# Eight places for parts of gathered key and value rows, and one-hots of two gather stages made from digits on TensorE

### What does this kernel compute?

```python
# L1: attention
k_e = k[src] + e                       # e = edge_attr @ We
v_e = v[src] + e
alpha = einsum('ehd,ehd->eh', q[dst], k_e) / sqrt(D)
a = exp(alpha - segment_max(alpha, dst)[dst])
attn = a / segment_sum(a, dst)[dst]
out = segment_sum(attn[:, :, None] * v_e, dst)
...
# L3: gate
x_src = x[src] @ W_src + b_src
x_dst = x[dst] @ W_dst + b_dst
x_edge = concatenate([x[src], x[dst]]) @ W_edge + b_edge
gates = softmax(concatenate([x_src, x_dst, x_edge]) @ W_gate + b_gate)
out = segment_sum(gates[:, 0:1] * x_src + gates[:, 1:2] * x_dst + gates[:, 2:3] * x_edge, dst)
```

### What does the change do?

The places for gathered key and value rows of attention go from four to eight: four in `rows_flat`, two in a part of `w_flat`, two where the one-hots of VectorE were. Both stages make their one-hots from squared distances: the place of an edge's node in its block is split into two digits of base 16, and a bf16 product over six factors (squares, digits and ones) gives the squared distance of the digits, zero only where edge and node agree; ScalarE turns it into the one-hot with `Relu(1 - d)` as it copies it out of PSUM. The edges' four factors are made once, stored to `d_factor` and loaded by part by SyncE. In attention one product of 128 x 512 gives the transposed one-hot, and four products of 128 columns give the other 39 parts later, through the same bank; in the gate stage both are made at once, in two banks. In attention three unrolled turns of each stretch become four. The tail of attention keeps its one-hots as they were.

```diff
+KV_RING = 2 * PARTS
+DIGIT = 16
+FACTORS, EDGE_GIVEN = 6, 4
+EDGE_FACTORS = (64, 96)
+FACTOR_W = PARTS * U * P
...
-        step_rows = sb("step_rows", [64, STEPS], I32)
-        block_row, row0_row = (step_rows[k:k + 1, :] for k in range(2))
+        step_rows = sb("step_rows", [P, FACTOR_W // 2], I32)
+        block_row, row0_row = (step_rows[k:k + 1, 0:STEPS] for k in range(2))
...
+        factor_rows = step_rows[:].bitcast(BF16)
+        def edge_factors(k, r):
+            at = EDGE_FACTORS[k]
+            return factor_rows[at:at + FACTORS, r * U * P:(r + 1) * U * P]
+        node_rows_bf = sb("node_factors", [P, P], BF16)
+        def node_factors(k):
+            at = EDGE_FACTORS[k]
+            return node_rows_bf[at:at + FACTORS, :]
...
+        edge_digit_i = [edge_i[:, k * CHUNKS:(k + 1) * CHUNKS, :] for k in range(2)]
+        edge_factor = [part(h_flat, k * CHUNKS * P // 2, (CHUNKS, P), BF16) for k in range(EDGE_GIVEN)]
+        factors_at = EDGE_GIVEN * CHUNKS * P // 2
+        edge_digit = [part(h_flat, factors_at + k * CHUNKS * P, (CHUNKS, P)) for k in range(2)]
+        node_at = factors_at + 2 * CHUNKS * P
+        node_digit = part(h_flat, node_at, (2, P))
+        node_digit_i = part(h_flat, node_at + 2 * P, (P,), I32)
+        node_factor = part(h_flat, node_at + 3 * P, (FACTORS, P), BF16)
...
+        KV_PART = U * KV
+        assert 4 * RUN + ATT_W + 2 * KV_PART <= W_BLOCKS * D and PARTS * KV_PART <= TURN * GATE_ROW
+        kv_places = [(rows_flat, n * KV_PART) for n in range(PARTS)] + [(w_flat, 4 * RUN + ATT_W + n * KV_PART) for n in range(2)] \
+            + [(hot_flat, n * KV_PART) for n in range(2)]
+        kv_rows = [part(buffer, at, (U, KV)) for buffer, at in kv_places]
...
-        UNROLLED = 3
-        STORE_BACK, LOAD_BACK, WEIGHT_BACK, WEIGH_BACK, SUM_BACK, ADD_BACK = 3, 37, 38, 39, 40, 41
+        UNROLLED = 4
+        STORE_BACK, LOAD_BACK, WEIGHT_BACK, WEIGH_BACK, HOT_BACK, SUM_BACK, ADD_BACK = 3, 37, 38, 39, 39, 40, 41
...
+        def stretch_loop_of_two(engine, k, step):
+            turns = STRETCH_PARTS[k] // PARTS
+            first = UNROLLED if turns > UNROLLED + 1 else turns
+            for p in range(first * PARTS):
+                step(p // PARTS, p % PARTS)
+            if first < turns:
+                assert first % 2 == 0 and turns % 2 == 0
+                with engine.Fori(first // 2, turns // 2) as pair:
+                    for half in range(2):
+                        for r in range(PARTS):
+                            step(pair * 2 + half, r, pair, half)
...
         def att_load(sp, n, r):
...
-            wait(sp, sem("att_turned"), n - PARTS + 1)
+            wait(sp, sem("att_turned"), 2 * (n - PARTS + 1))
...
+            sp.dma_start(edge_factors(0, r)[0:EDGE_GIVEN, :], d_factor[:, ds(n * (U * P), U * P)]).then_inc(attr_in[r], 16)
...
         def att_sp_begin(sp):
+            sp.wait_ge(sem("factors_made"), 2)
+            sp.wait_ge(sem("factors_out"), 16 * (EDGE_GIVEN + len(EDGE_FACTORS)))
...
+            sp.dma_start(edge_factors(1, r)[0:EDGE_GIVEN, :], d_factor[:, ds(m * (U * P), U * P)]).then_inc(value_in[r], 16)
...
         def weighed(engine, of, turn, r):
...
-            engine.wait_ge(value_in[r], 16 * (turn + FIRST_PART[of] // PARTS + 1))
+            engine.wait_ge(value_in[r], 32 * (turn + FIRST_PART[of] // PARTS + 1))
...
-                r = n % PARTS
-                if n >= PARTS:
-                    pool.wait_ge(sem("kv_done"), n - PARTS + 1)
+                r = n % KV_RING
+                if n >= KV_RING:
+                    pool.wait_ge(sem("kv_done"), n - KV_RING + 1)
                 for at in range(n * U, (n + 1) * U):
-                    pool.indirect_dma_start(rows[:, r * U + at % U, 0:KV], None, tab_kv,
+                    pool.indirect_dma_start(kv_rows[r][:, at % U, :], None, tab_kv,
...
-        def hot_act(act, m, r, nth):
-            for u in range(U):
-                last = nc.scalar.activation(hot_sum[:, r * U + u, :], iota[:], ACT.Abs, bias=rel_col[:, ds(m * U + u, 1)], scale=-1.0)
-            last.then_inc(sem("hot_distance"), 1)
-            act.wait_ge(sem("hot_distance"), nth)
+        def hot_act(act, m, r):
+            wait(act, sem("win_done"), (m - PARTS + 1) * U)
             act.sem_inc(sem("turn"), 1)
-            rows_r = hot_sum[:, r * U:(r + 1) * U, :]
-            nc.scalar.activation(rows_r, rows_r, ACT.Relu, bias=1.0, scale=-1.0).then_inc(sem("hot_by_act"), 1)
+            act.wait_ge(sem("hot_turned"), m + 1)
+            nc.scalar.activation(hot_sum[:, r * U:(r + 1) * U, :], banks(1), ACT.Relu, bias=1.0, scale=-1.0).then_inc(sem("hot_by_act"), 1)
...
         def att_act(act, k):
             def copy(n, r):
-                act.wait_ge(sem("att_turned"), n + 1)
+                act.wait_ge(sem("att_turned"), 2 * n + 1)
...
-                nc.scalar.activation(hot_t[:, r % RING2], banks(1), ACT.Copy).then_inc(sem("att_copied"), 1)
+                act.wait_ge(sem("att_turned"), 2 * n + 2)
+                nc.scalar.activation(hot_t[:, r % RING2], banks(1), ACT.Relu, bias=1.0, scale=-1.0).then_inc(sem("att_copied"), 1)
...
-                    hot_act(act, m, rm, m + 1)
+                m, _, _, rm = part_of(k, i, r, HOT_BACK)
+                if summed_in_loop(k, m):
+                    hot_act(act, m, rm)
...
-                    act.wait_ge(sem("hot_distance"), TAIL_PART + (m - TAIL_PART) // 2 + 1)
+                    act.wait_ge(sem("hot_distance"), (m - TAIL_PART) // 2 + 1)
...
         def att_pe(pe, k):
-            def turn(n, whole, r):
-                pe.wait_ge(attr_in[r], 16 * U * (whole + 1))
-                pe.wait_ge(sem("hot_ready"), ATT_HOT0 + n + 1)
+            def turn(n, whole, r, hot_before):
+                pe.wait_ge(attr_in[r], 16 * (U + 1) * (whole + 1))
+                wait(pe, sem("att_copied"), 2 * n - 1)
+                for u in range(U):
+                    last = nc.tensor.transpose(banks(0)[:, u * D:(u + 1) * D], attr[:, r * U + u, :], ident[:])
+                last.then_inc(sem("att_turned"), 1)
                 wait(pe, sem("att_copied"), 2 * n)
+                if summed_in_loop(k, hot_before):
+                    pe.wait_ge(sem("hot_by_act"), hot_before + 1)
+                pe.sem_inc(sem("turn"), 1)
+                nc.tensor.matmul(banks(1), node_factors(0), edge_factors(0, r), start=True, stop=True).then_inc(sem("att_turned"), 1)
+            def hot_again(m, whole, r):
+                pe.wait_ge(value_in[r], 32 * (whole + 1))
+                pe.sem_inc(sem("turn"), 1)
+                pe.wait_ge(sem("att_copied"), 2 * (m + HOT_BACK + 1))
+                pe.sem_inc(sem("turn"), 1)
                 for u in range(U):
-                    nc.tensor.transpose(banks(0)[:, u * D:(u + 1) * D], attr[:, r * U + u, :], ident[:])
-                for u in range(U):
-                    last = nc.tensor.transpose(banks(1)[:, u * P:(u + 1) * P], hot[:, r * U + u, :], ident[:])
-                last.then_inc(sem("att_turned"), 1)
+                    last = nc.tensor.matmul(banks(1)[:, u * P:(u + 1) * P], edge_factors(1, r)[:, u * P:(u + 1) * P], node_factors(1),
+                                            start=True, stop=True)
+                last.then_inc(sem("hot_turned"), 1)
...
-                    turn(n, local + FIRST_PART[of] // PARTS, r)
+                    turn(n, local + FIRST_PART[of] // PARTS, r, part_of(k, i, r, HOT_BACK + 1)[0])
...
+                m, of, local, rm = part_of(k, i, r, HOT_BACK)
+                if summed_in_loop(k, m):
+                    hot_again(m, local + FIRST_PART[of] // PARTS, rm)
...
-            def make_hot(n, r):
-                nc.vector.tensor_tensor(hot[:, r * U:(r + 1) * U, :], iota[:].unsqueeze(1).broadcast_to((P, U, P)),
-                                        rel_col[:, ds(n * U, U)].unsqueeze(2).broadcast_to((P, U, P)),
-                                        ALU.is_equal).then_inc(sem("hot_ready"), 1)
-            def score_part(n, of, turn, r, m):
+            def score_part(n, of, turn, r, m, slot, loads):
...
-                key = rows[:, r * U:(r + 1) * U, 0:D]
+                key = kv_rows[slot][:, :, 0:D]
...
-                dve.wait_ge(rows_in[r], 16 * U * (whole + 1))
+                dve.wait_ge(rows_in[slot], 16 * U * (loads + 1))
...
-                nc.vector.tensor_tensor(values, e, rows[:, r * U:(r + 1) * U, D:KV], ALU.add)
+                nc.vector.tensor_tensor(values, e, kv_rows[slot][:, :, D:KV], ALU.add)
...
-            def step(i, r):
-                n, _, _, _ = part_of(k, i, r, 0)
-                if not isinstance(n, int) or n < ALL_PARTS:
-                    make_hot(n, r)
+            def step(i, r, pair=0, half=0):
...
-                    score_part(n, of, turn, rn, part_of(k, i, r, ADD_BACK)[0])
+                    at = n if isinstance(n, int) else FIRST_PART[k] + half * PARTS + r - 2
```

(87 more changed lines are left out.)

### Where does the old version spend its time?

How to read it: one execution, slowest core, us unless ns; L and a number is a source line. 1 busy time by engine, 2 the same in 40 slices (tenths; PEclk the granted TensorE clock), 3 DMA queues, 4 the chain that set the end, 5 groups by cost and what they waited for, 6 DMA issues and landing times.

```text
span 6825.6 us, 92124 instructions
## 1 busy us (share of the span) xinstructions
PE 4066.9 (60%) x23907; PEld 3238.2 (47%) x23908; DVE 3103.3 (45%) x9503; ACT 1333.6 (20%) x3578; POOL 2630.1 (39%) x2604
## 2 busy tenths in 40 slices
PE   0000000089999855666656666599999766666664
PEld 0000000056566655555655655466665666665563
DVE  3342332541311345566666567512313455555556
ACT  0000000110100212333333333300100222223223
POOL 6667667100000054544544543100000355555555
PEclk6555555589999977777777777799999755556555
DMA  9711111056565454555555542256455322322222
GB/s 360 274 55 37 49 49 37 0 163 190 170 192 192 128 158 148 168 155 150 175 151 149 174 140 80 88 191 192 154 190 164 83 79 80 80 78 80 80 79 68
DMA packets 537346, 892.87 MB, mean 131 GB/s; under 512 B 92522, under 2 KB 392140, under 8 KB 530910
## 3 DMA queue, kind: packets, MB, share of 16 engines
q1 hardware_dynamic: 420894, 611.37, 28.1%
q0 software_dynamic: 106912, 224.30, 12.2%
q10 hardware_dynamic: 9376, 55.32, 2.2%
HBM read 732.14 MB, written 158.57 MB: 130 GB/s over the span
## 4 chain that ended last, share of the span: by engine, by line
PE 41%; issue 21%; DVE 17%; another core or an unknown queue 13%; DVEq 3%; ACT 3%; DMA 1%; SPq 0%; ACTq 0%; POOL 0%; POOLq 0%
PE ps L819 24%; DVE work L615 4%; PE ps L1417 3%; PE ps L425 2%; PE ps L1811 2%; PE ps L1010 2%; DVE acc L1461 2%; PE ps L1404 1%; PE ps L1406 1%; PE ps L826 1%; ACT work L1779 1%; PE ps L1800 1%; DVE work L1849 1%; PE ps L1391 1%
## 5 line engine op out<-in xcount | busy, mean ns | idle before, releaser
L1289 POOL DMA_INDIRECT work<-tab_kv,src_col x832 | 856.2, 1029 | 1969.3 <-PE ps L1010 1130.9
L376 POOL DMA_INDIRECT work<-tab_gate,src_col x832 | 797.9, 959 | 1637.6 <-DMA tab_gate<-logits 1024.3
L494 POOL DMA_INDIRECT d_adj<-logits,address x782 | 775.7, 992 | 374.7 <-issue 242.6
L819 PE MATMUL ps<-hw 128*128 128x384 bf16 x5096 | 858.0, 329 | 40.0 <-DVE hw L798 32.1
L819 PE MATMUL ps<-hw,work 128*128 128x384 bf16 x5096 | 845.1, 326 | 0.0
L2106 PE MATMUL ps<-work 128*128 128x49 f32 x2 | 0.6, 418 | 1240.2 <-DVE work L2204 1240.2
L819 PEld LDWEIGHTS ps<-hw 128*128 128x128 bf16 x5096 | 501.1, 99 | 368.9 <-issue 17.1
L819 PEld LDWEIGHTS ps<-hw,work 128*128 128x128 bf16 x5096 | 498.8, 98 | 318.2
L864 DVE TENSOR_TENSOR work<-work,ps 128x128 f32 (+1 forms) x208 | 59.9, 288 | 1288.8 <-ACT work L851 1288.1
L1811 PE MATMUL ps<-logits,work 128*128 x1664 | 364.9, 342 | 461.2 <-ACT work L1779 401.5
L1811 PEld LDWEIGHTS ps<-logits,work 128*128 128x128 f32 x1664 | 347.7, 309 | 541.1 <-issue 541.1
(11 more groups left out here) (419 smaller groups left out, 6762.4 us busy)
## 6 DMA issues: line engine op xcount, KB each, us to landing
hw<-d_adj SPq DMA_DIRECT2D x104, 800.0 KB, 4.3
work<-d_adj SPq DMA_DIRECT2D x104, 800.0 KB, 4.4
d_adj<-acc SPq DMA_DIRECT2D x52, 1568.0 KB
hw<-d_adj SPq DMA_DIRECT2D x104, 768.0 KB, 4.2
work<-d_adj SPq DMA_DIRECT2D x104, 768.0 KB, 4.3
work<-attr_dram SPq DMA_DIRECT2D x832, 64.0 KB
d_value<-work SPq DMA_DIRECT2D x208, 256.0 KB
hw<-d_keys ACTq DMA_DIRECT2D x49, 1024.0 KB
```

What stands on the lines that cost most here:

```text
L376: pool.indirect_dma_start(rows[:, r * U + u, 0:width], None, table, bass.IndirectOffsetOnAxis(sources[:, at:at + 1], 0)).then_inc(rows_in[ ...
L494: pool.indirect_dma_start(d_adj, bass.IndirectOffsetOnAxis(address[:, tile:tile + 1], 0), counts[:, tile:tile + 1], None).then_inc(adj_out ...
L819: last = nc.tensor.matmul(at, adj_half[2 * s + hf][:, k, :], xs[:, b, :], start=b == 0, stop=b == BLOCKS - 1)
L1289: pool.indirect_dma_start(rows[:, r * U + at % U, 0:KV], None, tab_kv, bass.IndirectOffsetOnAxis(src_col[:, at:at + 1], 0)).then_inc(rows_ ...
```

### How long did it take before?

| | before |
|---|---|
| time, median of 3 runs | 6834.77 us (6827.17 to 6835.04) |
| time of the profiled execution | 6827.71 us |
| span of the profiled execution | 6825.6 us |
| busy: PE, PE weight load | 4066.9 us (60%), 3238.2 us (47%) |
| busy: VectorE (DVE), ScalarE (ACT), GpSimd (POOL) | 3103.3 us (45%), 1333.6 us (20%), 2630.1 us (39%) |
| gathers of the attention stage | x832, 1029 ns each |
| gathers of the gate stage | x832, 959 ns each |
| PE busy, 3200 to 3450 us (attention) | 158.08 us of 250 us, granted clock 0.77 |
| DVE busy, 3200 to 3450 us (attention) | 154.36 us of 250 us |
| PE busy, 5600 to 6000 us (gate) | 272.06 us of 400 us, granted clock 0.56 |
| DVE busy, 5600 to 6000 us (gate) | 220.35 us of 400 us |

### Faster or slower?

Change in run time: +0.21%.

| | before | after |
|---|---|---|
| median, 34 runs each beside each other | 6830.53 us | 6845.74 us |
| ratio of after to before | | 1.0021, 95% interval 1.0015 to 1.0027 |
| span of the profiled execution | 6825.6 us | 6847.1 us |
| attention: first to last addition of keys | 1671.0 us | 1646.5 us |
| gate stage: first product for logits to last product for sums | 1388.1 us | 1435.4 us |

The change made the kernel 0.2% slower. One of the 34 runs of the changed kernel took 7787.9 us at a granted clock of 0.581; the ratio leaves it out. The two stages of the change moved in opposite ways: attention became 24.5 us shorter, the gate stage 47.3 us longer, together 22.8 us, which is the difference of the spans (21.5 us) within about a microsecond. VectorE has 253 us less to do, and the time did not fall.

A forecast was written before the change was run, and what follows sets the result against it. It saw attention bound by waits with no engine full, the gate stage by PE's waits, with GpSimd the next floor. From 6835 us it took 105 (attention) and 125 (gate stage), added 10 for the start: about 6615 us, range 6400 to 6800.

The forecast's parts named there:

- 125 us in the gate stage: Gate stage: 0.6 us a part saved, from less PE work and no wait for VectorE's one-hot, against ScalarE's second copy.
- I count 0.5 us a part, 105 us: Attention: saving from removing VectorE's one-hot, 0.69 us a part, and from eight places letting gathers run on.
- the value buffers stay two and SyncE gets more: Attention: a limit on the saving, two value buffers as before and two more SyncE transfers a part; no size given.
- The releaser that the profile could not name: Attention: VectorE idles 2.9 us before the key addition, mostly on an unnamed releaser, read as a transfer of rows or stored values.
- The rival that put 6400 us on the places: Attention: if places were the main limit, 1.5 us a part less, total about 6400 us; no chance of its own.
- Four f32 transposes of 0.41 us give way to one wide and four narrow bf16 products, about 1 us less on PE: Gate stage: replacing the transposes by five bf16 products was to save PE about 1 us a part.
- PE no longer waits for VectorE's one-hot: Gate stage: PE was to be free of this wait, part of the 0.6 us a part; no size of its own.
- The start, "hidden or 10 us": Kernel start: making the digits, some tens of short operations, was to hide behind the scatter or cost 10 us.
- The forecast of the slower side: Attention waits for transfers and the shared bank, 1 us more a part; gate stage gains nothing; 7045 us; slower had chance 0.15.

### Why was the prediction wrong?

It forecast 6615 us, faster; the kernel became 0.2% slower (ratio 1.0021, 1.0015 to 1.0027). It added up two savings, 105 us in attention and 125 us in the gate stage; attention became 24.5 us shorter and the gate stage 47.3 us longer. The main cause: VectorE's compare, the work that was taken away, set the pace of neither stage as far as the runs show, and the products that replaced it made PE's side of the gate stage slower. The number that shows the second: with the gate stage alone put back the changed kernel took 6810 us, 36 us less. What shows the first: with the compare gone, but the one-hots of the sums again made by ScalarE, attention took 1684.5 us, where it took 1671.0 us with the compare; and an undisturbed part of the gate stage takes 5.6 us with it and 5.8 us without. What the prediction took for late transfers is PE's results reaching the other engines late while GpSimd gathers; this adds about 1.1 us to the mean part of the gate stage before and after the change alike (5.6 to 6.7 us, 5.8 to 6.9 us).

- **"I count 0.5 us a part, 105 us" in attention, for the removed compare and the eight places.** It was 0.12 us a part, 24.5 us, and by the run just told it went with ScalarE's work and not with the compare. The places bring nothing: with four in place of eight the changed kernel took 6845.9 us, the same. GpSimd's long wait for VectorE was read as a shortage of places, but with eight it waited as long (228 us of 600 us, 227 us before). Of the compare's 143 us, 86 us came back as idle time before the key addition, with 107 us of a wait for the store of earlier values to land that the lines of the kernel before don't have. Without gathers this wait grows to 277 us where the kernel before has 24 us: SyncE issues its transfers in order, with two more a part, and the store stands behind the next part's attributes and factors, which wait for PE. In the timeline of the changed kernel without gathers VectorE's reduction ended at 3201.35 and the store that waits for it was issued at 3205.96; in that of the kernel before without gathers it was 3204.23 and 3204.41. No run took the two transfers away alone, so this is read from the timelines. That the value buffers stay two and SyncE gets more was in the prediction, and was given no price.

- **The releaser that the profile could not name, "which I read as a transfer, rows or stored values".** This step failed for both stages. It is PE's own result, arriving late. In the gate stage ScalarE waits for PE alone and still started more than 1 us after PE's last product in 72 of 145 parts, up to 3.6 us, with "remote" as the releaser of most. With plain rows in the gate stage this wait vanished (369.5 us to none) and the stage took 1210 us instead of 1435; with gathers of unread rows beside the plain ones it came back (316.3 us, stage 1420 us). So neither late rows nor scarce places do it there, but the gathering itself. In attention plain rows took the stage of the kernel before from 1671 to 1114 us, and ScalarE's wait on "remote" before its copy of PE's transposes from 548 us to none; PE's clock rose from 0.76 to 0.94 with it, so not all of the difference is the late results. The rival that put 6400 us on the places had the wrong mechanism.

- **"Four f32 transposes of 0.41 us give way to one wide and four narrow bf16 products, about 1 us less on PE".** Nothing was saved. 0.41 us is the mean duration of one, and they overlap: the same row gives 153.6 us busy for 149 parts, 1.03 us a part for all four. The five new products run from 6002.11 to 6003.14, also 1.03 us. Multiplying a mean by a count instead of taking the busy time was the error. The wide product shows it too: it lasts 0.60 us, and the next one starts 0.40 us after it did (6011.24 and 6011.64). For one bf16 product over 128 rows at the lower clock, the Trainium skill, "TensorE: Matmul & The Clock Gate", section "Single matmul latency", gives (219 + N)/1.2 ns, by which an estimate for 512 columns is 609 ns; the trace agrees with 602 ns, for a product over six rows.

- **"PE no longer waits for VectorE's one-hot" in the gate stage.** True and worthless. Undisturbed, a part took 5.6 us before and 5.8 us after (medians, 5500 to 6500 us), and both are PE's own round at the lower clock: transposes or products 1.03 us, ScalarE's copy 0.9 to 1.1 us, logits 1.7 us, sums 2.0 us. VectorE's compare ran beside it.

- **What was not foreseen: PE's clock.** In the gate stage it was granted 0.57 before and 0.50 after, and PE's busy time went from 4.6 us a part (272.06 us for 1191 instructions, 20 a part, in 5600 to 6000 us) to 4.8 us (276.85 us for 1215, 21 a part). With the transposes put back the clock was 0.59 and the kernel 36 us faster; with the second copy given to VectorE, and the products kept, it stayed 0.50 and by the medians a third of that came back, within the noise. Without gathers the gate stage before and after the change has 0.72 against 0.50, the median product for the sums takes 276 ns against 427 ns, and the stage 960 us against 1210 us. So in this stage the clock goes with the products that replaced the transposes. Whether their six rows or their type holds it down was not tried, nor were clock and copy taken fully apart.

- **The start, "hidden or 10 us", held**: the first key addition begins at 2418.5 us, as before at 2418.6.

The forecast of the slower side, more waits for transfers and the shared bank, had one true half, the waits for the store. The shared bank costs less than what it replaced: with the sums' one-hots made from `iota` by ScalarE again, and no product repeated, the kernel took 6877 us, slower by 31 us. What the bank costs by itself was not measured.

### What carries over to other kernels?

Before pricing work taken from an engine, look at the waits that depend on one producer only: if the waiting engine starts microseconds after that producer's last recorded work, with a releaser that the profile can't name, work taken from the waiting engine does not shorten them. Try the kernel with plain loads in place of the gathers to see what those cost, and put gathers of unread rows beside them to tell the gathering from late rows. Take an engine's occupancy from the busy time of a row divided by the parts, never from the mean duration times the count. And price the clock with the products: here the new ones took as long as the transposes (1.03 us a part), and the granted clock of the stage fell from 0.57 to 0.50 with them, for all the other products of the loop.

### What did the runs show of the hardware that was not expected?

- While GpSimd issues gathers, PE's completions reach the waiting engines late: up to 3.6 us in the gate stage of the changed kernel, 1.2 us a part in the mean, and 5.1 us in one part of attention before the change. Without gathers in the gate stage the largest delay was 0.12 us (155 parts). It is not the amount of traffic: with the rows loaded plainly attention moved 238 GB/s (2900 to 3500 us) against 156 GB/s with gathers, in a stage of 1114 us instead of 1671 us. Through which path the gathers hold PE's completions back is open, and so is whether the products themselves end late, as the profile models their ends.
- In attention PE's own products are held back as well, 0.71 us from one to the next where eight take 1.06 us.
- The whole price of gathering in this kernel, with the lower clock that goes with the waits, is 1014 us of 6836 us (ratio 0.8511 without it), though GpSimd's own gathers of both stages are busy for 856.2 us and 797.9 us beside the other engines.
- With the gathers away, PE's granted clock stayed at 1.2 GHz through a gate stage in which PE was busy 82% of the time, and was 0.72 in one in which it was busy 76%, with four f32 transposes of 128 rows a part in place of five bf16 products of six rows. In attention, which has the same kind of products after the change, the clock was 0.80 where it had been 0.76 (2900 to 3500 us, with gathers), and 0.91 against 0.94 without gathers.
